# Statistics chain moved to ScalarE, tail denominators in four column groups, key sums folded on GpSimd

## The edit

It has four parts that touch the time, and one of order.

- The statistics chain of a batch (offset, spread, variance, inverse root and one Newton step, on 128x2 values) has ten counted steps; six VectorE operations of it become ten ScalarE activations on one column each (`gn_square`, `gn_rstd`). VectorE keeps the reciprocal, which moves from the end of step 11 to a place before that step's residual.
- The tail's denominators (256 columns) are computed in four quarters of 64 columns, one on each of the four column groups that the blocks use; the four quarters are stored to DRAM by four more transfers, and the tail is spread from there.
- GpSimd adds the two halves of the key accumulator into one (`ks_folded`), and `key_sums` has one matmul for each 128 channels instead of two.
- The projected matrix's total stays in PSUM (`in_bank`) instead of going to `mt`; so `g_copy` waits for `kv_done`, not for `ml_ready`, and the second output bank of block 0 waits for `ml_ready`, not for `m_sum`.
- In step 12 GpSimd's `xn_low` of the next batch goes ahead of the key sum.

```diff
@@ store_z (sync)
                 sp.dma_start(zd[g], zt[:, g, :]).then_inc(z_stored[g], 16)
+                if g == 1:
+                    for j in range(4):
+                        k = HALF // 4
+                        sp.dma_start(zd_tail[:, j * k:(j + 1) * k],
+                                     zt[32 * j + 8:32 * j + 16, 1, j * k:(j + 1) * k]).then_inc(z_tail_stored, 16)
...
-                sp.wait_ge(z_stored[t // 8], 16 * (n + 1))
+                if t == LAST:
+                    sp.wait_ge(z_tail_stored, 64 * (n + 1))
+                else:
+                    sp.wait_ge(z_stored[t // 8], 16 * (n + 1))
...
@@ denominators (tensor)
-                blocks = range(8) if g == 0 else range(8, NBLK)
                 for s in range(2):
                     for c in range(CC):
                         w = WIN - 8 * s - c
                         for j in range(4):
                             t = 8 * g + 4 * s + j
-                            if t in blocks:
-                                k = size(t)
-                                final = t + 4 not in blocks and c == CC - 1
-                                last = mm(bank[32 * j:32 * j + 32, 0:k], swin[:, c, w:w + 32], q_of(n, t)[:, c, :],
-                                          start=(s == 0 and c == 0), stop=final)
+                            if g == 1 and s == 1:
+                                cols = slice(j * HALF // 4, (j + 1) * HALF // 4)
+                                data = q_of(n, LAST)[:, c, cols]
+                            else:
+                                cols = slice(0, BLK)
+                                data = q_of(n, t)[:, c, :]
+                            last = mm(bank[32 * j:32 * j + 32, cols], swin[:, c, w:w + 32], data,
+                                      start=(s == 0 and c == 0), stop=(s == 1 and c == CC - 1))
...
@@ key_sums (tensor)
-                pe.wait_ge(ks_done, NHB * (n + 1))
+                pe.wait_ge(ks_folded, n + 1)
                 for c in range(CC):
-                    for i in range(TILES):
-                        last = mm(bank[:, c:c + 1], kacc[:, i, c * P:(c + 1) * P], ones,
-                                  start=(i == 0), stop=(i == TILES - 1))
+                    last = mm(bank[:, c:c + 1], kacc[:, 0, c * P:(c + 1) * P], ones, start=True, stop=True)
...
@@ statistics (vector)
             def gn_offsets(n):
...
-                v.tensor_copy(gmean[:], psX[:, 1, 0:CC])
+                v.tensor_scalar(gmean[:], psX[:, 1, 0:CC], -1.0, None, ALU.mult)
                 v.tensor_tensor(gdev[:], mv[:, :, 0], psX[:, 1, 0:CC], ALU.subtract).then_inc(gn_step, 1)
-                v.tensor_tensor(gtmp[:], gdev[:], gdev[:], ALU.mult).then_inc(gn_step, 1)
-                v.tensor_tensor(gvar[:], gtmp[:], mv[:, :, 1], ALU.add).then_inc(gn_step, 1)
...
-            def gn_rstd(n):
+                v.tensor_scalar(gvar[:], psX[:, 1, 0:CC], GN_EPS, None, ALU.add)
+                v.tensor_scalar(gdev[:], psX[:, 1, 0:CC], GN_EPS, -0.5, ALU.add, ALU.mult).then_inc(gn_step, 1)
+
+            def gn_inverse(n):
                 dve.wait_ge(gn_sqrt, n + 1)
                 v.reciprocal(grs[:], gtmp[:]).then_inc(gn_step, 1)
-                v.tensor_tensor(gdev[:], grs[:], grs[:], ALU.mult).then_inc(gn_step, 1)
-                v.tensor_tensor(gdev[:], gdev[:], gvar[:], ALU.mult).then_inc(gn_step, 1)
-                v.tensor_scalar(gdev[:], gdev[:], -0.5, 1.5, ALU.mult, ALU.add).then_inc(gn_step, 1)
-                v.tensor_tensor(rstd[:], grs[:], gdev[:], ALU.mult).then_inc(gn_step, 1)
-                v.scalar_tensor_tensor(out=nbias[:], in0=gmean[:], scalar=-1.0, in1=rstd[:],
-                                       op0=ALU.mult, op1=ALU.mult).then_inc(gn_ready, 1)
...
@@ statistics (scalar)
+            def gn_square(n):
+                act.wait_ge(gn_step, 4 * n + 2)
+                for c in range(CC):
+                    last = a(gvar[:, c:c + 1], gdev[:, c:c + 1], ACT.Identity, bias=mv[:, c, 1:2], scale=gdev[:, c:c + 1])
+                last.then_inc(gn_spread, 1)
...
+            def gn_rstd(n):
...
+                act.wait_ge(gn_step, 4 * n + 4)
+                each(gtmp, grs, gdev, None, gn_newton)
+                act.wait_ge(gn_newton, 3 * n + 1)
+                each(gvar, gtmp, grs, halves3, gn_newton)
+                act.wait_ge(gn_newton, 3 * n + 2)
+                wait(act, xn_ready, NBLK * n)
+                each(rstd, gvar, grs, None, gn_newton)
+                act.wait_ge(gn_newton, 3 * n + 3)
+                each(nbias, gmean, rstd, None, gn_ready)
...
@@ step (scalar)
                 if has_u(n, t):
                     u_step(n, t)
+                if t == 10 and n + 1 < B:
+                    gn_square(n + 1)
+                if t == 11 and n + 1 < B:
+                    gn_rstd(n + 1)
                 if t < LAST:
                     key_high(n, 2 * t + 1)
...
@@ start (scalar)
+            gn_square(0)
             gn_root(0)
+            gn_rstd(0)
             act.wait_ge(w_loaded, 16 * 5)
...
@@ key_sum (gpsimd)
+                if h == NHB - 1:
+                    pool.wait_ge(ks_done, NHB * (n + 1))
+                    g.tensor_tensor(kacc[:, 0, :], kacc[:, 0, :], kacc[:, 1, :], ALU.add).then_inc(ks_folded, 1)
...
@@ step (gpsimd)
+                if t == LAST and n + 1 < B:
+                    xn_low(n + 1, 0)
                 key_sum(n, 2 * t)
...
-                elif n + 1 < B:
-                    xn_low(n + 1, 0)
```

More of the change, by code:

```diff
@@ L76, in build @@
         hmask = sb("hmask", [P, HPC])
-        consts = sb("consts", [P, 2])
-        ones, zeps = consts[:, 0:1], consts[:, 1:2]
+        consts = sb("consts", [P, 3])
+        ones, zeps, halves3 = consts[:, 0:1], consts[:, 1:2], consts[:, 2:3]
         biases = sb("biases", [P, 3, CC])
@@ L102, in build @@
         zd = nc.dram_tensor("z_rows", (2, P, BLK), F32, kind="Internal").ap()
+        zd_tail = nc.dram_tensor("z_tail_rows", (HPC * CC, HALF), F32, kind="Internal").ap()
         g_loaded = sem("g_loaded")
@@ L127, in build @@
         gn_var = sem("gn_var")
+        gn_spread = sem("gn_spread")
         gn_sqrt = sem("gn_sqrt")
+        gn_newton = sem("gn_newton")
         gn_ready = sem("gn_ready")
@@ L157, in build @@
         zt_ready = sem("zt_ready")
+        z_tail_stored = sem("z_tail_stored")
+        ks_folded = sem("ks_folded")
         z_stored = [sem(f"z_stored{i}") for i in range(2)]
@@ L190, in build, with in_bank @@
         z_places = [xn[:, 0], xn[:, 1], kt[:], zb[:, 0], zb[:, 1]]
+        def in_bank(bank):
+            return bank.rearrange("p (c n) -> p c n", c=CC)
         def size(t):
@@ L406, in store_z @@
                 sp.dma_start(zd[g], zt[:, g, :]).then_inc(z_stored[g], 16)
+                if g == 1:
[3 more added lines that the diff above has]
+                                     zt[32 * j + 8:32 * j + 16, 1, j * k:(j + 1) * k]).then_inc(z_tail_stored, 16)
             def spread(t, dst, s):
                 r = 32 * (t % 4) + 8 * (t % 8 // 4)
-                rows = zd[t // 8, r:r + 8]
+                rows = zd_tail if t == LAST else zd[t // 8, r:r + 8]
                 if t == LAST:
@@ L440, in load_z_last @@
                     sp.wait_ge(u_ready, blk_no(B - 1, t - 5))
-                sp.wait_ge(z_stored[t // 8], 16 * B)
+                if t == LAST:
+                    sp.wait_ge(z_tail_stored, 64 * B)
+                else:
+                    sp.wait_ge(z_stored[t // 8], 16 * B)
                 spread(t, z_places[t % 5][:, :, 0:size(t)], z_last[t % 5])
@@ L559, in gn_group_mean @@
                     pe.wait_ge(setup_done, 1)
-                pe.wait_ge(gn_step, 10 * n + 1)
+                pe.wait_ge(gn_step, 4 * n + 1)
                 mm(psX[:, 1, 0:CC], gavg[:], mv[:, :, 0], start=True, stop=True).then_inc(gn_mean, 1)
             def gn_group_var(n):
-                pe.wait_ge(gn_step, 10 * n + 4)
+                pe.wait_ge(gn_spread, n + 1)
                 mm(psX[:, 1, 0:CC], gavg[:], gvar[:], start=True, stop=True).then_inc(gn_var, 1)
@@ L691, in bank_free @@
                     elif ot == 0:
-                        pe.wait_ge(m_sum, on + 1)
+                        pe.wait_ge(ml_ready, on + 1)
                     elif ot != LAST:
@@ L697, in bank_free @@
                         elif ot == 7 and on + 2 < B:
-                            pe.wait_ge(gn_step, 10 * (on + 2) + 2)
+                            pe.wait_ge(gn_step, 4 * (on + 2) + 2)
                         elif ot == 8 and on + 2 < B:
-                            pe.wait_ge(gn_step, 10 * (on + 2) + 5)
+                            pe.wait_ge(gn_step, 4 * (on + 2) + 3)
                 output(on, ot, u, psX[:, 0:2], bank_free)
@@ L819, in gn_offsets @@
                 dve.wait_ge(gn_mean, n + 1)
-                dve.wait_ge(gn_step, 10 * n + 1)
-                v.tensor_copy(gmean[:], psX[:, 1, 0:CC])
+                dve.wait_ge(gn_step, 4 * n + 1)
```

(73 more changed lines are left out.)

## The program it belongs to

```python
x = random normal (16, 256, 80, 80)

def _gn(v, G=32, eps=1e-5):
    g = v.reshape(B_, G, C_ // G, H_, W_)
    m = jnp.mean(g, axis=(2, 3, 4), keepdims=True)
    s = jnp.var(g, axis=(2, 3, 4), keepdims=True)
    return ((g - m) / jnp.sqrt(s + eps)).reshape(v.shape)

def _L0_conv_ref(x, qkv_w, qkv_b, pos_enc, proj_w, proj_b):
    xt = x.reshape(b1, c1, -1).transpose(0, 2, 1)          # B, N = 6400, C = 256
    q, k, v = jnp.split(xt @ qkv_w.T + qkv_b, 3, axis=-1)
    q = jax.nn.relu(q)
    k = jax.nn.relu(k + pos_enc[:, :N, :])
    q, k, v = map(to_heads, (q, k, v))                     # 8 heads of 32
    z = 1.0 / (jnp.einsum('bic,bc->bi', q, k.sum(axis=1)) + 1e-06)
    kv = jnp.einsum('bjc,bjd->bcd', k, v)
    out = jnp.einsum('bic,bcd,bi->bid', q, kv, z)
    out = out.reshape(B, h, N, C // h).transpose(0, 2, 1, 3).reshape(B, N, C)
    return (out @ proj_w.T + proj_b).transpose(0, 2, 1).reshape(b1, c1, h1, w1)

x = x + _L0_conv_ref(_gn(x), ...)
```

## The kernel as it stood

| | before |
|---|---|
| time, median of 3 runs | 2663.91 us (2662.24 to 2664.78) |
| the profiled execution's own time | 2665.23 us |
| its span | 2663.4 us |
| TensorE matmul busy | 2593.6 us, 97%, 15812 instructions |
| TensorE weight load busy | 2214.4 us, 83% |
| GpSimd busy | 1974.8 us, 74%, 1218 instructions |
| ScalarE busy | 1661.0 us, 62%, 2544 instructions |
| VectorE busy | 1603.5 us, 60%, 2500 instructions |
| GpSimd key sum (L1267) | 368 of 1297 ns |
| granted TensorE clock | 0.998 of full |

### Its profile

One profiled execution on the slowest core, in us unless ns is written; L12 is line 12 of the kernel. 1 busy time (PEld: TensorE's weight loads), 2 busy tenths in 40 slices (PEclk: granted clock), 3 DMA queues, 4 the chain that ended last, 5 costly groups with the idle time before them and its releaser, 6 DMA issues.

```text
span 2663.4 us, 44657 instructions
## 1 busy us (share of the span) xinstructions
PE 2593.6 (97%) x15812; PEld 2214.4 (83%) x15812; DVE 1603.5 (60%) x2500; ACT 1661.0 (62%) x2544; POOL 1974.8 (74%) x1218
## 2 busy tenths in 40 slices
PE   4989999999999999999999999999999999999998
PEld 4878888788888888888888888888878888788886
DVE  6655656566665565656656555566666666555547
ACT  4656666566666656656566666656656566665664
POOL 5958777687786868768687786877768678686875
PEclk9999999999999999999999999999999999999999
DMA  7557867677776767767677677776868777675668
GB/s 257 185 171 240 274 219 260 221 258 248 240 262 230 267 221 256 265 225 251 229 251 263 229 262 250 253 256 217 263 217 267 237 249 257 211 256 192 229 208 296
DMA packets 323163, 641.99 MB, mean 241 GB/s; under 512 B 24704, under 2 KB 46080, under 8 KB 322944
## 3 DMA queue, kind: packets, MB, share of 16 engines
q1 hardware_dynamic: 322944, 639.14, 71.5%
HBM read 519.25 MB, written 119.80 MB: 240 GB/s over the span
## 4 chain that ended last, share of the span: by engine, by line
PE 80%; DVE 6%; issue 5%; ACT 4%; POOL 3%; DMA 2%; ACTq 0%; SPq 0%; DVEq 0%; POOLq 0%
PE banks L582 18%; PE banks L606 17%; PE banks L639 16%; PE banks L594 12%; PE banks L596 6%; PE banks L573 5%; PE banks L624 4%; ACT xn L1051 2%; DVE kk L875 1%; DVE stats L853 1%; DVE banks L870 1%; POOL hl L1253 1%; ACT kk L1073 1%; POOL kacc L1267 1%; ACT xt L1068 1%
## 5 line engine op out<-in xcount | busy, mean ns | idle before, releaser
L1267 POOL TENSOR_TENSOR kacc<-kacc,kt 128x512 f32<-128x512 f32 x368 | 477.4, 1297 | 330.8 <-ACT kt L1080 328.6
L582 PE MATMUL banks<-wqk,hl 128*128 128x256 f32 x4608 | 646.4, 290 | 12.8 <-POOL hl L1253 12.8
L1253 POOL TENSOR_TENSOR hl<-xn,hl 128x512 fp32r<-128x512 f32 x384 | 493.9, 1309 | 213.1 <-ACT hl L1063 212.9
L859 DVE TENSOR_TENSOR xt<-banks,xt 128x512 fp32r<-128x512 f32 x400 | 274.5, 686 | 567.6 <-ACT xt L1068 567.5
L606 PE MATMUL banks<-hl,wqk 128*128 128x512 f32 x2304 | 601.2, 396 | 12.9 <-DVE xr L889 12.9
L582 PEld LDWEIGHTS banks<-wqk,hl 128*128 128x128 f32 x4608 | 576.0, 191 | 17.7 <-POOL hl L1253 17.7
L594 PE MATMUL banks<-kk,xt 128*128 128x512 f32 x1600 | 584.5, 399 | 4.1 <-DVE kk L875 4.1
L639 PE MATMUL banks<-uhl,mhl 128*128 128x512 f32 (+1 forms) x2316 | 542.4, 383 | 2.1 <-DVE xr L889 2.1
L639 PEld LDWEIGHTS banks<-uhl,mhl 128*128 128x128 f32 x2316 | 424.2, 188 | 89.8 <-issue 2.5
L606 PEld LDWEIGHTS banks<-hl,wqk 128*128 128x128 f32 x2304 | 406.0, 188 | 108.1 <-DVE xr L889 17.1
L1287 POOL TENSOR_TENSOR q<-q,zb 128x1024 f32<-128x1024 f32 x180 | 433.7, 2409 | 78.0 <-DMA zb<-z_rows 77.8
(11 more groups left out here) (117 smaller groups left out, 2406.8 us busy)
## 6 DMA issues: line engine op xcount, KB each, us to landing
posb<-pos_plus_bk SPq DMA_DIRECT2D x375, 256.0 KB, 4.9
xs<-in_x SPq DMA_DIRECT2D x184, 512.0 KB, 6.8
xa<-in_x SPq DMA_DIRECT2D x184, 512.0 KB, 6.1
xr<-in_x SPq DMA_DIRECT2D x184, 512.0 KB, 3.9
zb<-z_rows SPq DMA_DIRECT2D x184, 512.0 KB, 6.0
y<-xr SPq DMA_DIRECT2D x184, 512.0 KB, 7.1
z_rows<-zt SPq DMA_DIRECT2D x32, 256.0 KB, 5.4
xr<-in_pos SPq DMA_DIRECT2D x25, 256.0 KB, 5.1
```

Source lines behind the costliest of these rows:

```text
L582: last = mm(psK[:, par(n, h), i * C:(i + 1) * C], hl_of(t)[:, a, c, s:s + P], wqk[:, w, c, C:2 * C], start=(j == 0), stop=(j == len(terms) ...
L1253: g.tensor_tensor(hl_of(t)[:, 1, :, s], xn_of(n, t)[:, :, s], hl_of(t)[:, 0, :, s], ALU.subtract).then_inc(xl_ready, 1)
L1267: g.tensor_tensor(both, both, kt[:, par(n, h), :], ALU.add).then_inc(ks_done, 1)
```

## Forecast, written ahead of the run

The prediction took TensorE to bound the kernel, busy 97% of the span. Its terms, -16 (waits) - 9 (denominators) - 6.5 (key sums) + 2 (start) = -29.5 us, gave 2636 us, between 2621 and 2651.

## Measured

Faster: a run takes 1.2% less time than it did.

The kernel with the change takes 2629.45 us (median of 4 runs, 2625.36 to 2630.69), against 2663.07 us before (4 runs): the ratio is 0.9875, with a 95% interval of 0.9856 to 0.9894. That is 33.6 us less. The spans of the two profiled executions differ by 35.9 us, 2663.4 against 2627.5 us.

A forecast was written before the change was run, and what follows sets the result against it.

The forecast's parts named there:

- TensorE sets the time: Whole kernel: TensorE is busy 97% of the span, so a matmul or wait that goes comes off the end.
- The terms of 9 and 6.5 us: TensorE passes: quartered tail denominators save about 0.56 x 16 = 9 us, four fewer key-sum passes about 0.4 x 16 = 6.5 us.
- The waits were expected to give 16 us: TensorE's idle at batch junctions, 200 to 2500 us: about 16 of 19.1 us come back.
- the statistics chain held TensorE up: Junction: VectorE's chain starts ScalarE's normalisation 2.90 us late; VectorE's residual is late too, so TensorE waits 1.29 us a time.
- GpSimd's new order is an aside: GpSimd at the junction: its subtraction goes ahead of its key sum; named in one sentence, without a size.
- GpSimd's fold of the key sums stands before a gap: GpSimd's key accumulator: the fold, half of the page's 1.30 us for a key sum, stands before a gap.
- The start was expected to cost 2 us: Kernel start: some 2 us paid, since the chain now holds ScalarE ahead of the weights.
- The eight activations on ScalarE: Junction: eight tiny activations, about 0.2 us each, some 2 us with waits, but earlier, where ScalarE has slack.
- the strongest way to slower: Delayed key rounding makes TensorE wait 0.5 us a batch, short passes cost 1.8 us, no wait goes: about 2672 us; slower 0.03.
- The sum of -29.5 us: Whole kernel: waits -16, denominators -9, key sums -6.5, start +2 us.

## Review

### Why the prediction was right, and where it was off

The main cause of the 33.6 us is that TensorE no longer waits where one batch passes into the next: over 14 batches its waits fell by 21.1 us of the profiled 35.9 us. They fell because the statistics chain left VectorE and because GpSimd's subtraction for the next batch (the low part of its first block) went ahead of the last key sum; with either of the two moves taken back, most of the waits return (18.1 and 22.0 of 25.9 us). The passes that TensorE no longer runs gave 15.0 us in the same 14 batches. Start and end moved by less than a microsecond each.

- **That TensorE sets the time, and that both passes and waits come off the end: right.** With the old denominators and key sums put back a batch took 160.94 us from one start of the key sums to the next, instead of 159.87 us. That is just what the two groups of passes save from their start to that of the next group, 0.62 us for the denominators and 0.45 us for the key sums. The terms of 9 and 6.5 us measured 9.9 and 7.2 us over 16 batches. The whole kernel lost only 10.4 us with these passes back, since TensorE then came later to the waits that were left. (The first was put at 0.56 us a batch, though 1.03 less the expected 0.45 us is 0.58; this changes the sum by 0.3 us.)
- **The waits were expected to give 16 us, and gave 21.1 us: the term was too small.** It was taken from the idle time shown before TensorE's instructions, 19.1 us between 200 and 2500 us. From start to start a junction with both waits lost 2.39 us where 1.83 us of idle was shown, and a batch that shows no idle still lost some 0.25 us. By the period the kernel before held 2279.05 - 14 x 160.94 = 25.9 us of waits.
- **That the statistics chain held TensorE up: right, for part of the gain.** The prediction's path was that ScalarE starts the next batch's first normalisation only when VectorE's chain is over, and that VectorE's residual and then TensorE are late for it. With the chain back on VectorE, and the new order kept, the kernel took 2640.94 us, and its 14 batches held 18.1 us of waits, mostly for VectorE's residual.
- **That GpSimd's new order is an aside: wrong.** The prediction named it in one sentence and gave it no share. With the old order put back, and the chain on ScalarE, the kernel took 2652.89 us and its 14 batches held 22.0 us of waits, now for GpSimd's subtraction. With both changed 4.7 us are left. The two waits stand behind each other: without the first, TensorE comes 1.4 us earlier to the place where it needs the subtraction, and in the old order that stood behind a key sum that waits for ScalarE's last work.
- **That GpSimd's fold of the key sums stands before a gap, and so costs nothing: right only with the new order.** With the old order the fold's 0.74 us lay between key sum and subtraction, and most batches waited 1.36 us; with the fold taken out as well it was 0.57 us, and the 14 batches took 4.4 us less, though TensorE ran its four passes again. So with the old order the fold costs more than the passes that it saves.
- **Why the chain was slow on VectorE** was left open by the prediction, which only read 2.31 us for a product of 128x2 elements. The engine and the size are not the reason: with the chain on VectorE, but three GpSimd operations beside it cut to two columns (that kernel leaves out part of the work), the product fell to 0.16 us, ScalarE started the normalisation without a wait, and the kernel took 2623.03 us, 17.9 us less than with GpSimd at work (of 14.0 us of shown waits that went with it, 2.3 us were for GpSimd's own subtraction). The kernel before says the same by itself: the product took 1.2 to 2.3 us in ten of 16 batches, where a GpSimd operation was running, and 0.16 us in the other six, where none was; TensorE's ten waits for the residual come in just those ten batches.
- **The start was expected to cost 2 us.** It cost 3.1 us at the first transposition (33.20 us after, 30.09 us before), but at the first key sums the kernel after was 0.4 us ahead: at the first junction TensorE waited 3.17 us before and 0.69 us after. So in the end the term cost nothing.
- **The eight activations on ScalarE** take 2.2 us at their place, as expected, and delay no work that TensorE waits for: its only wait for ScalarE between 200 and 2500 us is one of 0.2 us. So the strongest way to slower did not come about. Its 2672 us does not follow from its own terms either: 0.5 x 16 = 8 us of waits and 0.77 x 16 = 12.3 us of passes, less 6.5 us for the key sums, with 2 us for the start, come to 15.8 us more than before, some 2680 us.

The sum of -29.5 us was 4.1 us short of the measured 33.6 us. That it came so near is in part luck: the term for the waits was argued from the chain, and the chain alone would not have given it; the order, which had no share in the argument, came with it, and the start paid itself back.

Three things stay open. The three waits of 1.0 to 1.1 us that the kernel after keeps stand behind the second denominators, where GpSimd's scaling of a block waited 1.5 to 1.6 us longer than elsewhere for the transfer of the inverted denominators; why that transfer was late is not shown. Nor is what made the end 0.9 us longer. And the projected matrix's total, which now stays in PSUM, was put back in no run, so its share, if any, is not known.

### What to carry to other kernels

Before a wait is counted as won, look for the next thing that ends at the same point: here two engines were late for the same TensorE work, and each fix alone left the other's wait standing. Measure the worth of a stall from start to start of the group that waits, or from the period of the loop, not by the idle that is shown. A chain of tiny VectorE operations on SBUF operands beside a busy GpSimd can cost what is left of GpSimd's running operations, up to 2.3 us for one of them here instead of 0.16 us. Moving the chain to ScalarE and keeping GpSimd quiet beside it both took that away here, and a larger subtraction lost it with one operand in PSUM.

### What the runs showed of the hardware

A VectorE operation on two SBUF operands is held here until GpSimd's running operation ends. The product of 128x2 elements that began at 1284.79 us in the kernel before and took 2.31 us ended at 1287.10 us; GpSimd's timeline there:

```profile
1284.68 2.39 POOL L1287 TENSOR_TENSOR q<-q,zb 128x1024 f32<-128x1024 f32 x1
```

It ended at 1287.07 us. Over the 16 batches that product takes 160, 2304 and 2314 ns (min, median, max), while VectorE's reciprocal of the same width, with one SBUF operand, takes 153 to 166 ns throughout:

```profile
L843 DVE TENSOR_TENSOR rstd<-grs,gdev x16: 160/2304/2314, 25.8 to 2424.1; 128x2 f32<-128x2 f32 x16
```

```profile
L834 DVE RECIPROCAL grs<-gtmp x16: 153/156/166, 25.0 to 2423.1; 128x2 f32<-128x2 f32 x16
```

Six of the 16 products are fast, with 160 ns: those of the start and of five batches, and no GpSimd operation runs beside them. The other ten take 1222 to 2314 ns, and each ends 21 to 24 ns behind a GpSimd operation that was running. The low part of the projected matrix shows the same at full width: with both operands in SBUF it took 1192 ns in the mean before, with one in PSUM 680 ns after.

The Trainium skill says so in "SBUF — State Buffer", section "SBUF: two separate sides": VectorE, in a 2-port mode or with two SBUF inputs (the latter only against a GpSimd operation that reads SBUF), and GpSimd take a shared pair of ports as an exclusive lock, and whichever starts first keeps it for its whole instruction. The trace agrees, with 0.16 us against 2.31 us for the same instruction. The tensor-by-scalar operation with one SBUF operand was held as well (1092 ns in the mean, 235 ns with GpSimd quiet), as the page's clause on a 2-port mode would have it; which mode it ran in no run here shows.

ScalarE's activations on one column are not free: 285 ns in the mean with a scale from SBUF, 379 ns with a bias from SBUF too, and the root behind the first of them at the start drew one more table load of 1.28 us, of which some 0.4 us delayed the root.
